# Second batch's last output goes between the first batch's feed-forward chunks, at the end of a two-layer cross-attention kernel

## The chip, the cores and the metric

The program runs on one core of a Trainium2 chip. The metric is the time of one execution in microseconds (us) on the device; lower is better. Five engines have an instruction queue of their own and work through it in order: PE (matrix products and transposes), DVE, ACT and POOL (elementwise work), and SP, which here only issues DMAs. They wait for each other on semaphores.

## The reference, cut to what matters

There are two batches of 512 tokens with 128 features, and two transformer layers, each with self-attention, cross-attention and a feed-forward part. The change touches only the end of the second layer, so only that is shown; everything is in float32 there.

```python
ctx = _attend(q, k, v, None)          # cross-attention, 16 heads of 8
attn = jnp.transpose(ctx, (0, 2, 1, 3)).reshape(B, L, D_MODEL) @ W_cross_out
x = x + attn
nx = _ln(x, ln3_scale, ln3_bias)
ffn = jax.nn.relu(nx @ W1 + b1) @ W2 + b2      # 128 -> 512 -> 128
return x + ffn
```

## The kernel before, in words

Everything lives on the chip: `x` holds 8 blocks of 128 tokens (4 for each batch). The order on every engine is written out by hand. `ps` is the accumulator memory, 8 banks of 128x512.

The last cross-attention goes through the 8 token blocks v = 0 to 7 in a software pipeline. For the last blocks, the steps that matter are: PE multiplies weights with values; ACT copies that product to `ox` (`cross1_ox`, the instruction at L765); PE transposes `ox` (`cross1_oT`, L1257, four transposes); DVE divides by the sums of the softmax and writes `otok` (`cross1_out`, a reciprocal at L1694 and a product at L1696). `ox` and the bank that is transposed into exist once, so block v+1 can be copied when block v is transposed, and transposed when block v is written to `otok`.

Then each batch has its glue. With g = 10 for the first batch and g = 11 for the second: PE transposes the batch's `otok` (`out_T(6)` and `out_T(7)`, L833), ACT copies it (L528), PE multiplies it with `W_cross_out` (`out_proj`, L841, 4 products in 8 passes), DVE adds it to `x` (`residual`, L1361), takes mean and variance (`norm_stats`), POOL takes the power -1/2 (L410), DVE applies the norm (`norm_apply(g)`, L1345), PE transposes (`norm_T(g)`, L810), and ACT scales and shifts into `nT` (`norm_out(g)`, L520).

The feed-forward of batch b is `first_product1(b)`: 4 chunks of 128 hidden features, each one product 128x512 (L1292, two passes each, so 8 in the trace), into 4 banks of its own; `relu(b)`: 4 activations on ACT (L793), one for each chunk; `second_product(b)`: for each of 4 token blocks, 4 products that accumulate over the chunks (L1054, 16 products in 32 passes); then `residual(b)` on DVE, and the DMA that stores the batch. `add_bias` (L1366) adds the last bias to `x`, once `norm_apply` has read it.

Before the change, PE does the whole first product of batch 0, then `out_T(7)` and `out_proj(7)` of batch 1, then the whole second product of batch 0, and only then `norm_T(11)`, which the feed-forward of batch 1 starts from.

Of the kernel before, what the change touches and what calls it, by code (L numbers as in the profile page):

```python
# [31 lines left out]
B, N, M = 2, 512, 77  # L32
H, DH = 16, 8
NB = N // P
F1 = 1024
F2 = 512
NC = F2 // P
# [35 lines left out]
BIASES = ["L0_xattn_a1_bo", "L0_xattn_a2_bo", "L0_xattn_ff_b2", "L1_xattn_b2"]  # L73


def build(nc, ins, out):
    ctx = ExitStack()
    with ctx:
        def sb(name, shape, dt=F32):
            return ctx.enter_context(nc.sbuf_tensor(name, shape, dt))  # L80

        def sem(name):
            return ctx.enter_context(nc.semaphore(name))
# [33 lines left out]
        w2 = sb("w2", [P, NC, P])  # L117
# [107 lines left out]
        f_mm, f_act, f_mul, f_out, g_mm, g_act, g_out = (sem("f_" + n) for n in  # L225
            ["mm", "act", "mul", "out", "mm1", "act1", "out1"])
# [16 lines left out]
        def tok(b):  # L243
            return slice(NB * b, NB * b + NB)

        def feat(b):
            return slice(N * b, N * b + N)

        def glue_banks(stage, b):

            if stage == 0 and b == 1:
                return 7, 7
            if stage == 1:
                return 6 + b, 6 + b
            if stage == 4 and b == 1:
                return 7, 7
            return 4 * b, 4 * b + 1

        def after_attention(g):
            return [1, 2, 4, 5][g // B]  # L260
# [250 lines left out]
        def _(act):  # L511
# [3 lines left out]
            def norm_out(g):  # L515
                s, b = g // B, g % B
                act.wait_ge(ln_T, g + 1)
                if g == 0:
                    act.wait_ge(consts_dve, 1)
                nc.scalar.activation(nT[:, feat(b)], ps[:, glue_banks(s, b)[0], :], ACT.Identity,  # L520
                                     bias=cols[:, 2 * s + 1:2 * s + 2], scale=cols[:, 2 * s:2 * s + 1])\
                    .then_inc(ln_out, 1)

            def out_T(g):
                b = g % B
                bank = glue_banks(after_attention(g), b)[0]
                act.wait_ge(o_T, g + 1)
                nc.scalar.activation(oT[:, feat(b)], ps[:, bank, :], ACT.Copy).then_inc(o_Ts, 1)  # L528
# [127 lines left out]
            for b in range(B):  # L656
                for c in range(NC):
                    n = NC * b + c
# [94 lines left out]
            def cross1_copy(v):  # L753
                if not (isinstance(v, int) and v == 0):
                    act.wait_ge(y_pv, v)
                for k in range(4):
                    act.wait_ge(y_T, 4 * v + k + 1)
                    nc.scalar.activation(xpT1[:, GH * k * P:GH * (k + 1) * P], ps[0:M, 4 + k % 2, :], ACT.Copy)\
                        .then_inc(y_evac, 1)

            def cross1_ox(v):
                act.wait_ge(y_pv, v + 1)
                if not (isinstance(v, int) and v == 0):
                    act.wait_ge(y_oT, v)
                nc.scalar.activation(ox[:], ps[:, 6, :], ACT.Copy).then_inc(y_ox, 1)  # L765
# [18 lines left out]
            out_T(6)  # L784
            cross1_copy(B * NB - 1)
            cross1_ox(B * NB - 2)
            norm_out(10)
            cross1_ox(B * NB - 1)

            def relu(b):  # L790
                for c in range(NC):
                    act.wait_ge(g_mm, NC * b + c + 1)
                    nc.scalar.activation(gg[:, c, feat(b)], ps[:, 4 * b + c, :], ACT.Relu,  # L793
                                         bias=cols[:, COL_B1_1 + c:COL_B1_1 + c + 1]).then_inc(g_act, 1)

            relu(0)
            out_T(7)
            norm_out(11)
            relu(1)


        @block.tensor
        def _(pe):
            mm = nc.tensor.matmul

            def norm_T(g):
                b = g % B
                pe.wait_ge(ln_xhat, g + 1)
                for n in range(NB):
                    t = pe.transpose(ps[:, glue_banks(g // B, b)[0], n * P:(n + 1) * P], xhat[:, NB * b + n, :],  # L810
                                     ident[:])
                t.then_inc(ln_T, 1)
# [10 lines left out]
            def out_T(g):  # L823
                b = g % B
                bank = glue_banks(after_attention(g), b)[0]
                if g < 4:
                    pe.wait_ge(o_tok, g + 1)
                elif g < 6:
                    pe.wait_ge(p_norm, GH * (b + 1))
                else:  # L830
                    pe.wait_ge(y_norm, NB * (b + 1))
                for n in range(NB):
                    t = pe.transpose(ps[:, bank, n * P:(n + 1) * P], otok[:, b, n * P:(n + 1) * P], ident[:])  # L833
                t.then_inc(o_T, 1)

            def out_proj(g, w):
                b = g % B
                bank = glue_banks(after_attention(g), b)[1]
                pe.wait_ge(o_Ts, g + 1)
                for n in range(NB):  # L840
                    t = mm(ps[:, bank, n * P:(n + 1) * P], oT[:, N * b + n * P:N * b + (n + 1) * P], w,  # L841
                           start=True, stop=True)
                t.then_inc(o_wo, 1)
# [204 lines left out]
                    mm(ps[:, 4 * b + 2 * (c % 2) + 1, :], ffw1[:, c * P:(c + 1) * P], nT[:, feat(b)],  # L1048
                       start=True, stop=True).then_inc(f_mm, 1)

            def second_product(b, w):
                for n in range(NB):
                    for c in range(NC):
                        t = mm(ps[:, 4 * b, n * P:(n + 1) * P], gg[:, c, N * b + n * P:N * b + (n + 1) * P], w[:, c, :],  # L1054
                               start=(c == 0), stop=(c == NC - 1))
                return t
# [12 lines left out]
            norm_T(5)  # L1069
            pe.wait_ge(f_mul, NC)  # L1070
            second_product(0, ffw2).then_inc(f_out, 1)
            first_product(1, (0, 1, 2))
            norm_T(6)
            first_product(1, (3,))
            project_qkv(0)
            pe.wait_ge(f_mul, 2 * NC)
            second_product(1, ffw2).then_inc(f_out, 1)

            def max_unit(u):
# [206 lines left out]
                    norm_T(10)  # L1286


            def first_product1(b):
                pe.wait_ge(ln_out, 10 + b + 1)  # L1290
                for c in range(NC):
                    mm(ps[:, 4 * b + c, :], w1[:, c * P:(c + 1) * P], nT[:, feat(b)], start=True, stop=True)\  # L1292
                        .then_inc(g_mm, 1)

            pe.wait_ge(ld["l1b"], 32)
            first_product1(0)
            out_T(7)
            out_proj(7, wsq["L1_xattn_W_cross_out"][:])
            pe.wait_ge(g_act, NC)
            second_product(0, w2).then_inc(g_out, 1)  # L1300
            norm_T(11)
            first_product1(1)
            pe.wait_ge(g_act, 2 * NC)
            second_product(1, w2).then_inc(g_out, 1)

# [2 lines left out]
        def _(dve):  # L1308
# [31 lines left out]
            def norm_apply(g):  # L1340
                b = g % B
                dve.wait_ge(ln_rstd, g + 1)
                for n in range(NB):
                    k = NB * b + n
                    t = ts(xhat[:, k, :], x[:, k, :], mv[:, k, 0:1], rstd[:, k:k + 1], ALU.subtract, ALU.mult)  # L1345
                t.then_inc(ln_xhat, 1)
# [12 lines left out]
            def residual(b, bank_view):  # L1359

                return tt(x[:, tok(b), :], bank_view, x[:, tok(b), :], ALU.add).then_inc(res_ready, 1)  # L1361

            def add_bias(b, name, norms, count):
                dve.wait_ge(ln_xhat, norms)
                bc = bias_bc[name][:].unsqueeze(1).to_broadcast([P, NB, P])
                tt(x[:, tok(b), :], x[:, tok(b), :], bc, ALU.add).then_inc(bias_in, 1)  # L1366
                dve.wait_ge(bias_in, count)
# [324 lines left out]
            def cross1_out(v):  # L1692
                dve.wait_ge(y_oT, v + 1)
                nc.vector.reciprocal(grec4, o4[:, :, :, DH]).then_inc(y_rec, 1)  # L1694
                dve.wait_ge(y_rec, v + 1)
                tt(oflat[:, bass.ds(v * P, P)].rearrange("p (k g e) -> p k g e", k=4, e=DH), o4[:, :, :, 0:DH],  # L1696
                   grec4.unsqueeze(3).to_broadcast([P, 4, GH, DH]), ALU.mult).then_inc(y_norm, 1)
# [20 lines left out]
            norm_stats(10, EPS1)  # L1718
            cross1_out(5)
            norm_apply(10)  # L1720
            add_bias(0, BIASES[3], 11, 7)
            cross1_out(6)
            cross1_out(7)
            dve.wait_ge(o_wo, 8)
            residual(1, ps[:, 5, :])
            norm_stats(11, EPS1)
# [27 lines left out]
```

## Time and profile before

| what | value |
|---|---|
| median of 3 runs | 472.17 us |
| lowest and highest of them | 470.41 and 475.85 us |
| the profiled execution's own time | 472.54 us |
| its span, first to last instruction | 470.7 us |
| mean granted clock of PE, full is 1 | 0.855 |
| busy: PE, DVE, ACT, POOL | 352.2, 324.6, 248.7, 136.9 us |

The busy times are sums over stages that are limited by different engines; the change touches the last 30 us of the span only, and these are read instruction by instruction below. The 1.8 us between the span and the execution's own time lie outside of what the trace shows.

### The profile page before, as it was taken

To read this page: it belongs to the slowest core of one execution; us is meant where nothing else is said; L and a number is where in the kernel's file an instruction comes from. 1 tells how busy PE (TensorE), PEld (TensorE's weight loads), DVE (VectorE), ACT (ScalarE), POOL (GpSimd) and SP (SyncE) were. 2 spreads that over 40 slices of the span, in tenths; PEclk is the share of its full clock that TensorE was granted. 3 is DMA by queue.
4 is the path that set the end of the run, shared out by engine and by line. 5 is a ranking of instruction groups with operands and counts; after the bars stand their busy time and mean duration, and the time that the engine had idled before them with its cause. 6 is when DMAs were issued, how large, how long until landed. Compare 5 with 4: busy or idle time off the path is not lost.

```text
span 470.7 us, 9135 instructions
## 1 busy us (share of the span) xinstructions
PE 352.2 (75%) x3235; PEld 221.2 (47%) x3235; DVE 324.6 (69%) x607; ACT 248.7 (53%) x562; POOL 136.9 (29%) x185
## 2 busy tenths in 40 slices
PE   3778777877677734345689769689989996898676
PEld 2344445555454624235555534344545544566454
DVE  4898999899999688898555658675660307565430
ACT  2486878788768523343324320124558784677332
POOL 4065675587667704135000430000000000000000
PEclk9897988889989555655699989875899999999899
DMA  7319420000000000000000676400000000000001
GB/s 204 117 47 289 149 70 3 1 2 0 2 1 2 1 0 0 1 0 1 0 2 1 156 179 160 99 6 0 1 2 10 1 1 1 1 1 1 1 0 46
DMA packets 16506, 18.41 MB, mean 39 GB/s; under 512 B 1404, under 2 KB 15918, under 8 KB 16174
## 3 DMA queue, kind: packets, MB, share of 16 engines
q1 hardware_dynamic: 16452, 17.89, 14.3%
q8 instruction: 26, 0.43, 0.4%
q14 instruction: 12, 0.10, 0.1%
q10 hardware_dynamic: 16, 0.00, 0.0%
HBM read 9.43 MB, written 3.77 MB: 28 GB/s over the span
## 4 chain that ended last, share of the span: by engine, by line
PE 38%; DVE 33%; issue 15%; ACT 7%; POOL 3%; DVEq 1%; DMA 1%; POOLq 0%; ACTq 0%
DVE nmax L1422 7%; PE ps L1160 4%; PE ps L1145 4%; DVE nm L1595 3%; DVE share L1435 3%; DVE xmax L1513 3%; PE ps L1124 3%; PE ps L815 3%; ACT arena L581 3%; PE ps L1054 2%; PE ps L1100 2%; DVE xhat L1345 2%; DVE xsum L1523 2%; PE ps L908 2%; PE ps L1234 2%
## 5 line engine op out<-in xcount | busy, mean ns | idle before, releaser
L423 POOL TENSOR_SCALAR share<-arena,prec 128x512 f16<-128x512 f32 x128 | 90.0, 703 | 58.2 <-ACT prec L573 51.9
L581 ACT ACTIVATE arena<-ps,nmax 128x512 f32<-128x512 f32 x128 | 86.8, 684 | 32.1 <-DVE nmax L1422 32.0
L1422 DVE TENSOR_REDUCE nmax<-ps 128x2 f32<-128x1024 f32 x64 | 77.8, 1215 | 5.8 <-PE ps L908 5.6
L410 POOL TENSOR_TENSOR rstd<-vareps,neghalf 128x4 f32<-128x4 f32 x12 | 12.1, 1011 | 206.7 <-DVE vareps L1338 206.6
L908 PE MATMUL ps<-k_st,q_st 128*128 128x512 bf16 x128 | 51.6, 434 | 10.4 <-ACT arena L581 9.1
L921 PE MATMUL ps<-ident,share 128*128 128x128 f16 x512 | 46.1, 243 | 4.7 <-POOL share L423 3.7
L921 PEld LDWEIGHTS ps<-ident,share 128*128 128x128 f16 x512 | 38.8, 110 | 15.7 <-issue 7.4
L1435 DVE TENSOR_SCALAR share<-ps 128x1024 bf16<-128x1024 f16 x64 | 43.4, 679 | 2.5 <-PE ps L921 2.4
L1637 DVE TENSOR_REDUCE nm<-ps 128x128 f32 (+1 forms) x64 | 29.1, 489 | 18.0 <-PE ps L1126 17.9
L933 PE MATMUL ps<-vi,share 128*128 128x8 bf16 x512 | 23.4, 169 | 17.9 <-DVE share L1435 17.1
L703 ACT ACTIVATE arena<-ps 128x512 f32<-128x512 f32 x32 | 19.2, 599 | 29.2 <-PE ps L1147 29.0
L1145 PE MATMUL ps<-q_st,k_st 75*128 75x512 bf16 (+3 forms) x128 | 33.4, 327 | 0.4 <-DMA q_st<-scr_m 0.3
L1513 DVE TENSOR_REDUCE xmax<-ps 128x16 f32<-128x1232 f32 x16 | 22.9, 1432 | 12.9 <-PE ps L1224 10.7
L1361 DVE TENSOR_TENSOR x<-ps,x 128x512 f32<-128x512 f32 x12 | 8.3, 689 | 33.4 <-PE ps L841 19.8
L933 PEld LDWEIGHTS ps<-vi,share 128*128 128x128 bf16 x512 | 19.6, 101 | 24.7 <-DVE share L1435 24.1
L1595 DVE TENSOR_REDUCE nm<-ps 128x4 f32<-128x512 f32 (+3 forms) x16 | 23.5, 1489 | 9.7 <-PE ps L1103 9.7
L474 POOL TENSOR_TENSOR arena<-arena,xrec 128x1232 f32<-128x1232 f32 x8 | 18.0, 2247 | 39.7 <-DVE xrec L1529 38.3
L908 PEld LDWEIGHTS ps<-k_st,q_st 128*128 128x128 bf16 x128 | 12.4, 100 | 29.8 <-ACT arena L581 24.6
L1147 PE MATMUL ps<-mask_kq,identb 128*128 128x128 bf16 x128 | 25.7, 234 | 0.0
L581 ACT ACTIVATION_READ_ACCUMULATOR arena<-ps,nmax 128x1 f32 x128 | 25.4, 199 | 0.0
L969 PE MATMUL ps<-ident,x 128*77 128x128 f16 x128 | 15.1, 311 | 12.1 <-ACT x L634 12.1
L520 ACT ACTIVATE nT<-ps,cols 128x512 f32<-128x512 f32 x12 | 9.3, 776 | 27.2 <-PE ps L810 27.2
(194 smaller groups left out, 712.5 us busy)
## 6 DMA issues: line engine op xcount, KB each, us to landing
q_st<-scr_q SPq DMA_DIRECT2D x6, 384.0 KB
k_st<-scr_k SPq DMA_DIRECT2D x6, 384.0 KB
k_st<-zeros SPq DMA_DIRECT2D x1, 2048.0 KB, 12.6
k_st<-zeros SPq DMA_DIRECT2D x1, 1536.0 KB, 8.0
scr_i<-q_st SPq DMA_DIRECT2D x2, 384.0 KB, 2.6
scr_k<-share SPq DMA_DIRECT2D x5, 128.0 KB, 2.3
scr_k<-arena SPq DMA_DIRECT2D x5, 128.0 KB, 8.8
x<-in_x SPq DMA_DIRECT2D x2, 256.0 KB, 3.0
```

Source lines behind the costliest of these rows:

```text
L423: w = pool.tensor_scalar(p16[:, r, j, q, :], pexp[:, r, j, q, :], prec[:, j, q:q + 1], H16, ALU.mult, ALU.add)
L581: nc.scalar.activation(pexp[:, r, j, q, :], ps[:, 2 * j + q, :], ACT.Exp, bias=nmax[:, j, q:q + 1], accum_out=psums[:, j, q:q + 1]).then_i ...
L908: mm(ps[:, 2 * j + q, :], q4[:, b, t, at:at + P], k_z[:, b, t, g, :], start=True, stop=True).then_inc(a_scores, 1)
L921: t = pe.transpose(bank16(4 + j)[:, at:at + P], p16[:, i % 2, j, q, k * P:(k + 1) * P], ident16[:])
L933: t = mm(ps[:, 6 + b, at:at + DH], pT[:, j, q, k, :], vi[:, w:w + DH], start=(k == 0), stop=(k == NB - 1))
L1145: mm(ps[:, bank, at:at + n], k_st[0:ROWS, i * N + k * P:i * N + (k + 1) * P], q_st[0:ROWS, i * N + k * P:(i + 1) * N], start=True, stop=False)
L1147: t = mm(ps[:, bank, at:at + P], identb[:], mask_kq[:], start=False, stop=True)
L1422: nc.vector.tensor_reduce(nmax[:, j, :], ps[:, 2 * j:2 * j + 2, :], AX.X, ALU.max, negate=True)\
L1435: ts(pT[:, j], bank16(4 + j), H16, 255.0, ALU.subtract, ALU.min).then_inc(a_evac, 1)
L1513: nc.vector.tensor_reduce(xmax[:].rearrange("p (k h) -> p k h", k=4), s_view, AX.X, ALU.max)\
L1595: nc.vector.tensor_reduce(nm0[:, q, g, :], ps[:, bank:bank + 4, 0:(q + 1) * P], AX.X, ALU.max, negate=True)\
L1637: nc.vector.tensor_reduce(nmflat[:, bass.ds(i + (NB - 1) * H * b + H * q, 1)], ps[:, q % banks, 0:(q + 1) * P], AX.X, ALU.max, negate=True)\
```

## The change

No instruction's work is changed, and none is added but a repeat of waits. Four orders are changed:

- ACT: the last copy to `ox` goes ahead of `norm_out(10)`; `out_T(7)` goes ahead of the activations of chunks 1 to 3 of batch 0.
- PE: `out_T(7)` goes behind chunk 0 of `first_product1(0)`, and `out_proj(7)` behind chunk 1.
- PE: `norm_T(11)` goes ahead of the last token block of `second_product(0)`.
- DVE: `add_bias(0)` goes behind `cross1_out(6)` and `cross1_out(7)`.

```diff
             cross1_ox(B * NB - 2)
+            cross1_ox(B * NB - 1)
             norm_out(10)
-            cross1_ox(B * NB - 1)
-
-            def relu(b):
-                for c in range(NC):
+
+            def relu(b, chunks):
+                for c in chunks:
...
-            relu(0)
+            relu(0, (0,))
             out_T(7)
+            relu(0, (1, 2, 3))
             norm_out(11)
-            relu(1)
+            relu(1, range(NC))
...
-            def second_product(b, w):
-                for n in range(NB):
+            def second_product(b, w, blocks=range(NB)):
+                for n in blocks:
...
-            def first_product1(b):
+            def first_product1(b, chunks):
                 pe.wait_ge(ln_out, 10 + b + 1)
-                for c in range(NC):
+                for c in chunks:
...
-            first_product1(0)
+            first_product1(0, (0,))
             out_T(7)
+            first_product1(0, (1,))
             out_proj(7, wsq["L1_xattn_W_cross_out"][:])
+            first_product1(0, (2, 3))
             pe.wait_ge(g_act, NC)
-            second_product(0, w2).then_inc(g_out, 1)
+            second_product(0, w2, (0, 1, 2))
             norm_T(11)
-            first_product1(1)
+            second_product(0, w2, (3,)).then_inc(g_out, 1)
+            first_product1(1, range(NC))
...
             norm_apply(10)
-            add_bias(0, BIASES[3], 11, 7)
             cross1_out(6)
             cross1_out(7)
+            add_bias(0, BIASES[3], 11, 7)
```

On PE, the end of the program stands like this before (`ident,xhat` is `norm_T`, `ident,ox` is `cross1_oT`, `nT,w` the first product, `ident,otok` is `out_T`, `w,arena` the second product):

```order
L810 MATMUL ps<-ident,xhat 128x128 x4
L1257 MATMUL ps<-ident,ox 128x128 x4
L1292 MATMUL ps<-nT,w 128x512 x4
L833 MATMUL ps<-ident,otok 128x128 x4
L841 MATMUL ps<-w_L_xattn_W_cross_out,xhat 128x128 x4
L1054 MATMUL ps<-w,arena 128x128 x16
L810 MATMUL ps<-ident,xhat 128x128 x4
L1292 MATMUL ps<-nT,w 128x512 x4
L1054 MATMUL ps<-w,arena 128x128 x16
```

The same place on PE in the changed program, whose lines are numbered one higher there:

```order
L811 MATMUL ps<-ident,xhat 128x128 x4
L1258 MATMUL ps<-ident,ox 128x128 x4
L1293 MATMUL ps<-nT,w 128x512
L834 MATMUL ps<-ident,otok 128x128 x4
L1293 MATMUL ps<-nT,w 128x512
L842 MATMUL ps<-w_L_xattn_W_cross_out,xhat 128x128 x4
L1293 MATMUL ps<-nT,w 128x512 x2
L1055 MATMUL ps<-w,arena 128x128 x12
L811 MATMUL ps<-ident,xhat 128x128 x4
L1055 MATMUL ps<-w,arena 128x128 x4
L1293 MATMUL ps<-nT,w 128x512 x4
L1055 MATMUL ps<-w,arena 128x128 x16
```

The transposes and the out-projection of batch 1 moved up by three and two chunks of the first product of batch 0, and the transposes of its norm by four of the 16 products behind it.

On ACT, what stands there is, as the difference between the two programs (`ox` is the copy, `nT` is `norm_out`, `arena` are the activations, `xhat` the copy of `out_T(7)`):

```order
-L765 ACTIVATE ox<-ps 128x512
-L520 ACTIVATE nT<-ps,cols 128x512
-L765 ACTIVATE ox<-ps 128x512
-L793 ACTIVATE arena<-ps,cols 128x512 x4
-L528 ACTIVATE xhat<-ps 128x512
+L765 ACTIVATE ox<-ps 128x512 x2
+L520 ACTIVATE nT<-ps,cols 128x512
+L793 ACTIVATE arena<-ps,cols 128x512
+L528 ACTIVATE xhat<-ps 128x512
+L793 ACTIVATE arena<-ps,cols 128x512 x3
```

The last copy to `ox` moved ahead of `norm_out(10)`, and the copy behind `out_T(7)` ahead of three activations.

## Rows read from the trace of the kernel before

**Rows 1.** The chain that ended last, 436 to 471 us: start, us, what.

```profile
440.45 1.01 POOL rstd L410
441.46 13.70 issue
455.16 1.05 POOLq L78
...
456.24 1.12 DVE xhat L1345 x4
...
457.41 0.67 PE ps L810 x4
...
458.11 0.79 ACT nT L520
...
458.94 3.71 PE ps L1292 x8
...
462.67 0.69 ACT arena L793
...
463.41 3.85 PE ps L1054 x32
...
467.29 0.69 DVE x L1361
```

**Rows 2.** The timeline: start, us, engine, line, operation; in brackets idle before, releaser.

```profile
451.71 1.16 PE L841 MATMUL ps<-w_L_xattn_W_cross_out,xhat 128*128 128x128 f32 x8 [0.83 <-ACT xhat L528]
...
452.70 3.74 PE L1054 MATMUL ps<-w,arena 128*128 128x128 f32 x32
452.90 0.69 DVE L1361 TENSOR_TENSOR x<-ps,x 128x512 f32<-128x512 f32 x1 [6.49 <-PE ps L841]
```

**Rows 3.** The timeline from 441 to 447 us.

```profile
441.00 0.63 PE L1257 MATMUL ps<-ident,ox 128*128 128x128 f32 x4 [0.53 <-DVE otok L1696]
441.50 1.12 DVE L1345 TENSOR_SCALAR xhat<-x,mv,rstd 128x128 f32<-128x128 f32 x4 [0.64 <-POOL rstd L410]
442.65 0.69 DVE L1366 TENSOR_TENSOR x<-x,bc_L_xattn_b 128x512 f32<-128x512 f32 x1
...
442.67 0.66 PE L810 MATMUL ps<-ident,xhat 128*128 128x128 f32 x4 [1.04 <-DVE xhat L1345]
443.36 0.78 ACT L520 ACTIVATE nT<-ps,cols 128x512 f32<-128x512 f32 x1 [4.11 <-PE ps L810]
443.37 0.26 DVE L1694 RECIPROCAL grec<-ps 128x16 f32<-128x16 f32 x1
...
444.04 0.59 ACT L765 ACTIVATE ox<-ps 128x512 f32<-128x512 f32 x1
...
444.68 1.12 PE L1257 MATMUL ps<-ident,ox 128*128 128x128 f32 x4 [1.36 <-ACT ox L765]
...
445.59 4.85 PE L1292 MATMUL ps<-nT,w 128*128 128x512 f32 x8
445.83 0.26 DVE L1694 RECIPROCAL grec<-ps 128x16 f32<-128x16 f32 x1 [1.88 <-PE ps L1257]
446.13 0.29 DVE L1696 TENSOR_TENSOR otok<-ps,grec 128x128 f32<-128x128 f32 x1
```

**Rows 4.** The timeline, copies and activations of the two batches.

```profile
450.28 0.60 PE L833 MATMUL ps<-ident,otok 128*128 128x128 f32 x4
...
451.07 0.59 ACT L528 ACTIVATE xhat<-ps 128x512 f32<-128x512 f32 x1
...
460.10 0.69 ACT L793 ACTIVATE arena<-ps,cols 128x512 f32<-128x512 f32 x1 [1.22 <-PE ps L1292]
```

**Rows 5.** Busy time in stretches: length; PE, PEld, DVE, ACT, POOL; PE's granted clock; DMA.

```profile
440.47:444.68 4.21, 1.29 (x9) 0.84 (x9) 2.71 (x9) 1.26 (x2) 0.99 (x1) 1.00 0.00 0
444.68:448.10 3.42, 3.42 (x7) 1.92 (x8) 0.55 (x2) 0.56 (x1) 0.00 (x0) 0.50 0.02 5
448.10:450.28 2.18, 2.18 (x6) 0.90 (x5) 0.00 (x0) 1.47 (x3) 0.00 (x0) 1.00 0.00 0
```

## The prediction

> **What bounds the kernel now.** The change touches the last 30 us, so I read the chain that ended last, backwards from the end [rows 1]. The tail is plain: the second batch's norm on DVE (456.24), its transposes on PE (457.41), `norm_out(11)` on ACT (458.11), the first product (458.94), the last activation (462.67), the second product (463.41), the residual (467.29) and the store. Each starts within 0.05 us of the end of the one before; nothing of it is changed. So whatever the change gains or loses is how much earlier or later than 458.94 the first product of batch 1 starts.
>
> Ahead of that the chain loses the thread: 13.70 us of "issue" from 441.46 to 455.16. The timeline fills it. Second: norm 11 waits for `out_proj(7)`, which ended so late that DVE began its residual at 452.90 after 6.49 us without work; from there to the end of the norm's application, 456.24 + 1.12 = 457.36, it is 4.46 us of DVE and POOL in a row [rows 1, 2]. Meanwhile PE did the second product of batch 0, from 452.70 to 456.44, and then idled [rows 2]. Third: `out_proj(7)` was late because PE had the whole first product of batch 0 ahead of it, 4.85 us from 445.59, and that itself was late because it stands behind the last `cross1_oT`, which waited 1.36 us for the copy to `ox` [rows 3]. The copy ran at 444.04 because ACT did `norm_out(10)` first. So the second batch's chain is a row of short waits in which PE does batch 0's products at the wrong time.
>
> **The change part by part.** I rebuild the timeline from 442.62, the end of `norm_apply(10)` (441.50 + 1.12); up to there nothing moves.
>
> *The copy to `ox`, and `add_bias(0)`.* The copy needs the transposes that end at 441.00 + 0.63 = 441.63 [rows 3]. Ahead of `norm_out(10)` it runs from about 441.67 to 442.26, while ACT waits anyway: its row for `norm_out(10)` shows 4.11 us of idle time before it. It costs nothing; that cover would be gone only if the transposes came over a microsecond later. On DVE `cross1_out(6)` no longer stands behind `add_bias(0)` (442.65, 0.69): it takes 0.59 us from its reciprocal to the end of the product (445.83 to 446.42), so it ends near 443.24, before `norm_T(10)` on PE does (442.67 + 0.66 = 443.33). Then the last `cross1_oT` follows directly, 443.34 to 443.97 at 0.63, and `cross1_out(7)` ends at 444.58. `add_bias(0)` goes behind that and ends near 445.3; the next DVE instruction waits for `out_proj(7)`, far later, so it is free.
>
> *Start of the first product.* It needs `norm_out(10)`, done at 443.36 + 0.78 = 444.14, and PE, free at 443.97. With the 0.05 us that the second batch shows between the two (458.11 + 0.79 to 458.94) it starts at 444.19 instead of 445.59: **1.40 us gained**.
>
> *From there to the second product of batch 0.* Before, 445.59 to 452.70 is 7.11 us. In the changed order it is four chunks with the last activation, `out_T(7)` and `out_proj(7)`. The chunks with the activation show their undisturbed price in batch 1: 463.41 - 458.94 = 4.47 [rows 1]. `out_T` adds 0.60 to 0.66 [rows 3, 4], and `out_proj` 452.70 - 451.71 = 0.99 [rows 2]. Do PE and ACT wait for each other in between? Chunk 0 ends near 444.19 + 2 x 0.43 to 0.46 = 445.08 (3.71 us for 8 passes); its activation starts 1.16 us behind the chunk's start (460.10 against 458.94) and ends at 446.04; `out_T(7)` is on PE until 445.74, when `otok` has long been written; its copy on ACT runs behind the activation from 446.04 to 446.63 (0.59); PE does chunk 1 until about 446.63. So `out_proj` starts with a wait of 0 to 0.1 us, which I take as 0.05. Before, this same pair showed 0.83 us of waiting [rows 2], which is now covered by chunk 1. Sum 4.47 + 0.65 + 0.99 + 0.05 = 6.16: **0.95 us gained**, and the second product starts at 450.35. No row shows a product and transposes alternating as here; each of three switches may cost 0 to 0.1 us, by the seamless passage from 445.59 + 4.85 = 450.44 to `out_T` at 450.28 at one end and the 0.99 of `out_proj`, already including one switch, at the other; I take 0.
>
> *`norm_T(11)` within the second product.* `out_proj(7)` starts at 446.68; DVE follows 452.90 - 451.71 = 1.19 us later at 447.87, and the norm is applied 4.46 later, at 452.33. Twelve of 16 products take 3.84 x 3/4 = 2.88 us, so PE arrives at `norm_T(11)` at 453.23, 0.9 us after its data: PE does not wait, and this slack is what has to go before the new wait costs anything. If it does, the last four products of batch 0 and the whole of batch 1 queue behind it on PE. The transposes end 0.69 later for ACT, `norm_out(11)` ends at 454.70, and PE meanwhile does the last four products until 453.23 + 0.66 + 0.96 = 454.85. The first product of batch 1 starts at 454.9 at the latest of the two. From the second product's start that is 4.55 us against 458.94 - 452.70 = 6.24 before: **1.69 us gained**. On DVE the residual of batch 0 now comes at about 455, earlier than before, and its store too, so SP's queue is not delayed.
>
> *Sum.* 1.40 + 0.95 + 1.69 = 4.04 us. From the profiled execution's 472.54 this gives 468.5; that execution lies 0.37 above the median of the runs, so the forecast is 472.17 - 4.04 = **468.1 us**, a gain of 0.86%. I count 1%, 4.7 us, as about the least that a measurement of this kernel tells from no change (its three runs spread by 5.4 us).
>
> **The clock is in the sum.** PE was granted the full clock until 444.68, then 0.50 (1.2 GHz of 2.4) until 448.10; in the 4.21 us before the fall PE was busy for only 1.29, with transposes [rows 5]. The half clock cost the last `cross1_oT` 1.12 - 0.63 = 0.49 and the first product 4.85 - 3.71 = 1.14 [rows 1, 3], together 1.63 of the 4.04. I take it that the fall goes, since from 443.34 the transposes, then chunk 0 from 444.19, close the gap that preceded it.
>
> **The rivals.** *The clock falls all the same.* The idle 1.04 us before `norm_T(10)` remains [rows 3], and between 440.47 and 444.19 PE still has only three sets of transposes, 1.92 us. A half clock for 3.42 us, as before, takes half of the work that PE would do in it, up to 1.7 us: 469.8 us. For it speaks that little changes before 444.19; against it, that PE is busy without a break after it. The Trainium skill (TensorE: Matmul & The Clock Gate, Part 4: PE-mode transpose) speaks for it: the full clock does not engage for transposes, and they do not count as PE work in the same way. The first half of that is not what this trace shows, 0.63 us for four at the full clock and 1.12 at the half [rows 3]; the second half it leaves open, since transposes were all that preceded the fall. A neighbour of this rival: in some executions of the kernel before, the fall may be absent, and then they have 1.63 us less to gain.
>
> *The waits come back in the middle.* ACT's copy of `out_T(7)` now stands behind an activation, and `out_proj(7)` waits for it; if chunk 1 does not cover it, the 0.83 us return, 468.9 us. For it: the two ends above lie within 0.05 us of each other; against: a half clock apart, both sides are priced from rows.
>
> *Slower than before.* PE's work from 444.19 to 454.9 has no slack except about 0.7 us for the last activation of batch 0. If the clock falls early and stays at half through it, the 8 passes take 0.86 each for 0.43 and the rest in like measure (1.12 for 0.63): some 9.5 us more, 477 to 478 us. It decides from 4.04 us on, that is when PE works at the half clock for more than 8.1 us. Against it: before, it rose again after 3.42 us of unbroken work [rows 5], and the changed stretch is no less dense.
>
> *The edit does not do what it says*, because something else holds the first product of batch 1. The order shows all four moves, and every wait that I found is one of those above; I give it nothing beyond the second rival.
>
> **How the numbers follow.** The forecast 0.5; clock falls all the same, or was not down before, 0.33; waits in the middle 0.12; slower 0.05. The forecast's own error, 0.3 us for the switches and the hand-overs, and about 1 us for medians of so noisy a kernel, puts some 0.2 of the chance past 1%; the two middle rivals lie within 1%. Faster by over 1%: 0.22; within 1%: 0.74; slower by over 1%: 0.04. The range goes from 465.9 (the sum, a hand-over or two less, and noise) to 471.4 (469.8 and noise).
>
> **What would show it.** In the changed kernel: first product of batch 0 starting 1.4 us earlier relative to `norm_apply(10)`; a granted clock of 1.00 from there to the end; `out_proj(7)` with under 0.1 us of waiting; `norm_T(11)` on PE without a wait for DVE; 10.7 us from the start of the first product of batch 0 to that of batch 1, for 13.35 before. I am wrong if `norm_T(11)` waits for the norm (DVE's chain then sets the time), or if the half clock appears past 444 us.

## The result, and the profile after

The changed kernel took 465.44 us (median of 4 runs, 463.27 to 467.70), beside 471.90 for the kernel before (4 runs): 0.9865 of its time, 95% interval 0.9821 to 0.9909. The forecast of 468.1 us had the direction and not the size, and the range from 465.9 missed the median by 0.5 us. The profiled execution took 465.88 us, with a span of 464.2.

Where the time went is read in two pieces. I split each span where the first batch's last norm is applied, at the end of the DVE group that answers to 441.50 + 1.12 = 442.62 in [rows 3]. Ahead of that is the **upstream**, in which every engine has the same instructions in both kernels but for the early copy to `ox`, which runs on ACT from 439.55 while it has nothing else to do; behind it is the **tail**. Before: 442.62 and 28.1. After: 439.32 + 1.11 = 440.43 and 464.2 - 440.43 = 23.8. So the tail gave 4.3 us, and 2.2 us of the difference between these two executions arose upstream, where nothing else was changed.

The chain that ended last, of the changed kernel (start, us, what):

```profile
440.49 0.67 PE ps L811 x4
441.16 0.02 issue
441.18 0.79 ACT nT L520
441.97 0.14 issue
442.11 1.10 PE ps L1293 x2
443.20 0.44 PE ps L834 x4
443.64 0.86 PE ps L1293 x2
444.50 1.13 PE ps L842 x8
445.62 1.73 PE ps L1293 x4
447.36 0.02 issue
447.38 0.69 ACT arena L793
448.08 0.04 issue
448.12 2.94 PE ps L1055 x24
451.07 0.44 PE ps L811 x4
451.50 0.89 PE ps L1055 x8
452.40 3.69 PE ps L1293 x8
456.09 0.02 issue
456.11 0.70 ACT arena L793
456.81 0.04 issue
456.85 3.85 PE ps L1055 x32
```

Compare it with [rows 1]: the 13.70 us of "issue" are gone, and PE runs nearly without a break from 442.11 to the end. The norm of batch 1, which stood on the chain before, is nowhere on it now. The only holes that PE has left are two of 0.76 us (447.36 to 448.12 and 456.09 to 456.85), for the last activation of each batch.

The timeline of the changed kernel, at the places of [rows 2 and 3] (start, us, engine, line, operation; idle before and releaser in brackets):

```profile
439.55 0.60 ACT L765 ACTIVATE ox<-ps 128x512 f32<-128x512 f32 x1 [2.48 <-PE ps L1258]
...
441.07 0.63 PE L1258 MATMUL ps<-ident,ox 128*128 128x128 f32 x4
...
444.47 1.16 PE L842 MATMUL ps<-w_L_xattn_W_cross_out,xhat 128*128 128x128 f32 x8
...
449.07 1.11 DVE L1349 TENSOR_SCALAR xhat<-x,mv,rstd 128x128 f32<-128x128 f32 x4 [1.12 <-POOL rstd L410]
...
450.90 0.60 PE L811 MATMUL ps<-ident,xhat 128*128 128x128 f32 x4
451.54 0.78 ACT L520 ACTIVATE nT<-ps,cols 128x512 f32<-128x512 f32 x1 [3.47 <-PE ps L811]
```

The copy to `ox` runs before `norm_out(10)`; the last `cross1_oT` takes 0.63 instead of 1.12; `out_proj(7)` (L842) starts with no idle time of PE before it; the norm is applied at 450.18, and PE comes for it at 450.90 without a wait.

Three stretches of the changed kernel, which answer to [rows 5] (length; PE, PEld, DVE, ACT, POOL; PE's granted clock; DMA):

```profile
438.26:442.11 3.85, 1.88 (x16) 1.29 (x13) 2.30 (x10) 1.37 (x2) 1.01 (x1) 1.00 0.00 0
442.11:445.62 3.51, 3.51 (x17) 2.19 (x18) 0.81 (x2) 1.86 (x3) 0.00 (x0) 1.00 0.00 0
...
448.12:460.70 12.58, 11.79 (x76) 9.17 (x76) 2.50 (x6) 3.52 (x5) 0.92 (x1) 1.00 0.08 22
```

The clock stays at 1.00. Where before PE was busy for 1.29 of 4.21 us and the clock then fell to half, it is busy for 1.88 of 3.85 here, and the clock does not fall.

### The profile page after: what moved, and what is told of

Its sections match the earlier page's. It is cut to its first block, busy times and chain, and to the rows that moved or that the text cites. A ratio compares the mean times of both kernels' runs of the same rounds, so it can differ in the third digit from the quotient of the medians.

```text
span 464.2 us, 9135 instructions
## 1 busy us (share of the span) xinstructions
PE 348.9 (75%) x3235; PEld 219.2 (47%) x3235; DVE 324.1 (70%) x607; ACT 248.3 (53%) x562; POOL 136.5 (29%) x185
## 4 chain that ended last, share of the span: by engine, by line
PE 42%; DVE 32%; issue 12%; ACT 8%; POOL 4%; DVEq 1%; ACTq 0%; POOLq 0%
DVE nmax L1426 7%; PE ps L1161 4%; PE ps L1146 4%; DVE nm L1599 3%; PE ps L1055 3%; PE ps L816 3%; DVE xmax L1517 3%; DVE share L1439 3%; ACT arena L581 3%; PE ps L1125 3%; PE ps L1101 2%; DVE xhat L1349 2%; DVE xsum L1527 2%; PE ps L811 2%; PE ps L1235 2%
## 5 line engine op out<-in xcount | busy, mean ns | idle before, releaser
L909 PE MATMUL ps<-k_st,q_st 128*128 128x512 bf16 x128 | 50.4, 428 | 9.9 <-ACT arena L581 8.4
L922 PE MATMUL ps<-ident,share 128*128 128x128 f16 x512 | 45.0, 239 | 5.2 <-POOL share L423 4.9
L922 PEld LDWEIGHTS ps<-ident,share 128*128 128x128 f16 x512 | 37.7, 108 | 16.3 <-issue 7.0
L1517 DVE TENSOR_REDUCE xmax<-ps 128x16 f32<-128x1232 f32 x16 | 22.9, 1432 | 12.9 <-PE ps L1225 10.7
L1146 PE MATMUL ps<-q_st,k_st 75*128 75x512 bf16 (+3 forms) x128 | 31.3, 310 | 0.3 <-ACT arena L705 0.3
L1148 PE MATMUL ps<-mask_kq,identb 128*128 128x128 bf16 x128 | 24.5, 225 | 0.0
L1522 DVE TENSOR_TENSOR arena<-ps,xmax 128x1232 f32<-128x1232 f32 x16 | 23.1, 1442 | 0.8 <-ACT arena L751 0.3
```

The lines of the kernel that those rows point to most:

```text
L909: mm(ps[:, 2 * j + q, :], q4[:, b, t, at:at + P], k_z[:, b, t, g, :], start=True, stop=True).then_inc(a_scores, 1)
L922: t = pe.transpose(bank16(4 + j)[:, at:at + P], p16[:, i % 2, j, q, k * P:(k + 1) * P], ident16[:])
L1146: mm(ps[:, bank, at:at + n], k_st[0:ROWS, i * N + k * P:i * N + (k + 1) * P], q_st[0:ROWS, i * N + k * P:(i + 1) * N], start=True, stop=False)
L1148: t = mm(ps[:, bank, at:at + P], identb[:], mask_kq[:], start=False, stop=True)
L1517: nc.vector.tensor_reduce(xmax[:].rearrange("p (k h) -> p k h", k=4), s_view, AX.X, ALU.max)\
```

## The experiments

**The changed kernel and the kernel before, once more, unaltered**, against the same runs on one chip.

> The changed kernel once more, unaltered. The span is split at the end of the application of the first batch's last norm on DVE: what comes before is the upstream (442.6 us before, 440.4 after), what follows is the tail (28.1 before, 23.7 after). Theory 1: the change acts on the tail alone, and the rest of the 6.4 us between the medians is scatter of the upstream from one execution to the next. Then the tail is 23.7 again within 0.2, the upstream lies anywhere from 440 to 444, and the gain over five rounds comes nearer to 4.4 us, 467 to 468. Rival: the changed program is also faster upstream. Then the upstream is near 440.4 again and the gain stays near 6.4 us.

> The kernel before, unaltered, as a control. Theory 1: tail 28.1, within the cost of one fall of the clock (26.5 if the clock does not fall in it), upstream anywhere from 439 to 445, ratio to the kernel before 1.000 with an interval of about 0.4% to either side. Rival, that the upstream belongs to the program: upstream 442.6 within 0.5.

The changed kernel: 466.92 us, ratio 0.9876 (0.9823 to 0.9930); tail 23.8, upstream 441.25. The control: 472.23, ratio 0.9997 (0.9959 to 1.0036); tail 28.1, upstream 444.12. The tails repeat to 0.1 us. The upstream of the same program moved by 0.8 and 1.5 us, so its length is not fixed by the program; but the gain came down only to 5.9 us, between the two theories.

**The early copy alone.** Only the order of ACT and of DVE is changed:

```diff
             cross1_ox(B * NB - 2)
+            cross1_ox(B * NB - 1)
             norm_out(10)
-            cross1_ox(B * NB - 1)
...
             norm_apply(10)
-            add_bias(0, BIASES[3], 11, 7)
             cross1_out(6)
             cross1_out(7)
+            add_bias(0, BIASES[3], 11, 7)
```

> From the kernel before, only the earlier copy to ox on ACT and the later add_bias on DVE. Theory: first product of batch 0 starts 1.4 us earlier and the clock stays at full, so that out_proj(7) ends 2.5 us earlier and the tail is 25.6. Rival: the clock falls all the same, the tail is 26.7.

469.0 us; tail 25.7, as the theory said. Its timeline:

```profile
442.22 0.63 PE L1257 MATMUL ps<-ident,ox 128*128 128x128 f32 x4
...
443.25 3.67 PE L1292 MATMUL ps<-nT,w 128*128 128x512 f32 x8 [0.41 <-ACT nT L520]
...
449.19 3.74 PE L1054 MATMUL ps<-w,arena 128*128 128x128 f32 x32
```

The first product takes 3.67 for 4.85 before, and the clock did not fall. From the end of the norm's application (441.59) the second product of batch 0 starts after 7.60 us, for 10.08 before. In the changed kernel it is 448.12 - 440.43 = 7.69: moving `out_T(7)` and `out_proj(7)` between the chunks brings the second product of batch 0 no earlier at all. What it brings earlier is the norm of batch 1.

**The interleaving alone.** From the changed kernel, these two orders and that of `norm_T(11)` are put back:

```diff
             cross1_ox(B * NB - 2)
-            cross1_ox(B * NB - 1)
             norm_out(10)
+            cross1_ox(B * NB - 1)
...
-            second_product(0, w2, (0, 1, 2))
+            second_product(0, w2).then_inc(g_out, 1)
             norm_T(11)
-            second_product(0, w2, (3,)).then_inc(g_out, 1)
...
+            add_bias(0, BIASES[3], 11, 7)
             cross1_out(6)
             cross1_out(7)
-            add_bias(0, BIASES[3], 11, 7)
```

> From the kernel before, only out_T(7) behind chunk 0 and out_proj(7) behind chunk 1, with norm_T(11) behind the whole second product. Theory: the norm of batch 1 is then ready before the second product of batch 0 ends, the first product starts late as before, the clock falls as before, and the tail is 27.4: this part alone is worth only 0.7 us. Rival, that the three parts add up as the terms of the sum do: 27.1 or less.

470.97 us; tail 27.0, which misses the theory's 27.4 and lies on the rival's side. The timeline tells why the rival's reason is wrong all the same:

```profile
445.22 1.91 PE L1293 MATMUL ps<-nT,w 128*128 128x512 f32 x2
...
449.57 1.88 PE L1293 MATMUL ps<-nT,w 128*128 128x512 f32 x4
...
452.23 3.84 PE L1055 MATMUL ps<-w,arena 128*128 128x128 f32 x32 [0.78 <-ACT arena L793]
```

The second product starts 9.99 us after the norm, for 10.08 before. The 0.83 us of waiting for ACT's copy [rows 2] are covered, but the wait for the last activation, 0.78, which `out_T(7)` and `out_proj(7)` had covered before, takes their place. The 1.1 us that it gains lie behind the second product: `norm_T(11)` follows at once instead of waiting 0.97.

**`norm_T(11)` within the second product, alone.**

```diff
-            second_product(0, w2).then_inc(g_out, 1)
+            second_product(0, w2, (0, 1, 2))
             norm_T(11)
+            second_product(0, w2, (3,)).then_inc(g_out, 1)
```

> From the kernel before, only norm_T(11) ahead of the last token block of the second product. Theory: the norm of batch 1 is not ready there (it ends 4.66 us after the second product starts, of which three blocks take 2.9), so PE waits some 1.8 us with the last block queued behind, and the tail is 28.2, 0.1 longer than before. Rival, that the part is worth its term of the sum alone: 26.4.

472.26 us; tail 28.0. PE waits, and four products queue behind the wait:

```profile
457.22 0.66 PE L810 MATMUL ps<-ident,xhat 128*128 128x128 f32 x4 [1.86 <-DVE xhat L1346]
...
457.71 1.06 PE L1054 MATMUL ps<-w,arena 128*128 128x128 f32 x8
...
458.75 0.30 PEld L1292 LDWEIGHTS ps<-nT,w 128*128 128x128 f32 x2 [0.17 <-ACT nT L520]
```

1.86 us, 1.8 expected; alone this part gains nothing.

**`norm_T(11)` behind the second product, all else changed.**

```diff
-            second_product(0, w2, (0, 1, 2))
+            second_product(0, w2).then_inc(g_out, 1)
             norm_T(11)
-            second_product(0, w2, (3,)).then_inc(g_out, 1)
```

> From the changed kernel, with norm_T(11) put back behind the whole second product. Theory: the wait of norm, ACT and first product comes back whole, 1.1 us, tail 24.8. Rival, the term of the sum: 1.7 us, 25.4.

465.93 us; tail 24.6, 0.9 longer than in the changed kernel (1.1 expected, and the term of the sum excluded). The wait for norm and ACT stands in its timeline:

```profile
450.87 0.60 PE L811 MATMUL ps<-ident,xhat 128*128 128x128 f32 x4
452.34 3.70 PE L1293 MATMUL ps<-nT,w 128*128 128x512 f32 x8 [0.87 <-ACT nT L520]
```

**The clock, with fillers in the kernel before.**

```diff
+                if v == B * NB + 2:
+                    keep_busy(5)
                 if v >= 3:
                     cross1_oT(v - 3)
                 if v == B * NB + 1:
+                    keep_busy(3)
                     norm_T(10)
```

> From the kernel before, with filler products (3 ahead of norm_T(10), 5 ahead of the last cross1_oT, into a bank that is written anew before it is read again; their result is not used) that keep PE busy in its idle time. Theory: the clock stays at full through the first product of batch 0, and the tail is 26.5, 1.6 shorter than before. Rival: the clock falls all the same, or the fillers delay as much as they save: 28 or more.

472.63 us; tail 28.1, the rival's number. The stretches:

```profile
440.47:444.70 4.23, 2.99 (x18) 1.56 (x16) 2.74 (x9) 1.27 (x2) 1.01 (x1) 1.00 0.00 0
444.70:449.00 4.30, 4.29 (x16) 2.33 (x16) 0.55 (x2) 2.23 (x4) 0.00 (x0) 1.00 0.00 0
458.00:461.41 3.41, 3.41 (x5) 1.37 (x5) 0.00 (x0) 1.37 (x2) 0.00 (x0) 0.50 0.27 77
```

With PE busy for 2.99 of the 4.23 us instead of 1.29, the clock did not fall there, and the first product of batch 1 started 14.66 us behind the norm instead of 16.32: 1.66 gained, 1.6 expected. Then the clock fell at 458.00, at the start of that product, and took it back. So the fall at the first product of batch 0 costs 1.66 us. That the fall would come back at another place of the tail was not expected.

**The second product by chunks**, to fill the two holes that are left.

```diff
-            pe.wait_ge(g_act, NC)
-            second_product(0, w2, (0, 1, 2))
+            def second_by_chunk(b, chunks):
+                for c in chunks:
+                    pe.wait_ge(g_act, NC * b + c + 1)
+                    for n in range(NB):
+                        t = mm(ps[:, 4 * b, n * P:(n + 1) * P], gg[:, c, N * b + n * P:N * b + (n + 1) * P], w2[:, c, :],
+                               start=(c == 0 and n == 0), stop=(c == NC - 1), skip_group_check=True)
+                return t
+
+            second_by_chunk(0, (0, 1, 2))
             norm_T(11)
-            second_product(0, w2, (3,)).then_inc(g_out, 1)
+            second_by_chunk(0, (3,)).then_inc(g_out, 1)
             first_product1(1, range(NC))
-            pe.wait_ge(g_act, 2 * NC)
-            second_product(1, w2).then_inc(g_out, 1)
+            second_by_chunk(1, range(NC)).then_inc(g_out, 1)
```

> From the changed kernel, the second product in another order: all token blocks of one chunk of hidden features before the next chunk, so that PE waits for one activation at a time; norm_T(11) goes ahead of the last chunk. Theory: the 0.78 us that PE waits for the last activation is filled in both batches, tail 22.2, 1.5 us less than in the changed kernel. Rival: the same activation then ends last in another place, or the accumulation over four blocks at a time costs as much: 23.5 or more.

463.90 us, ratio 0.9841 (0.9809 to 0.9873). The tail was 23.1 in its trace, between the theory's 22.2 and the rival's 23.5, and part of that lies outside of the edit: the clock fell at the start of the first product, as the last `cross1_oT` in its timeline and then the stretch show.

```profile
437.90 1.09 PE L1258 MATMUL ps<-ident,ox 128*128 128x128 f32 x4
```

```profile
437.83:441.24 3.41, 3.41 (x11) 1.91 (x10) 1.15 (x3) 0.99 (x2) 0.00 (x0) 0.50 0.02 5
```

So the fall can still come with the early copy. It did not in the four traces of the unaltered changed kernel. Up to there the two programs are the same, and PE had done just as much: here are the 3.42 us ahead of this fall, and then the same place in the changed kernel, where the clock stayed at 1.00.

```profile
434.41:437.83 3.42, 1.86 (x36) 1.28 (x26) 2.57 (x13) 0.60 (x1) 1.01 (x1) 1.00 0.00 0
```

```profile
437.59:441.01 3.42, 1.86 (x36) 1.28 (x25) 2.57 (x13) 0.60 (x1) 1.01 (x1) 1.00 0.02 5
```

**The same with three fillers**, **the early copy alone, timed**, and both kernels once more.

```diff
                 if v == B * NB + 1:
+                    keep_busy(3)
                     norm_T(10)
```

> From the version with the second product by chunks, with three filler products in PE's idle time ahead of norm_T(10); their result is not used. Theory: the fall of the clock that its trace showed at the start of the first product is gone, tail 21.5 for 23.1, and the median some 0 to 1.6 us below the 463.9 of the version without the fillers. Rival: the clock falls all the same or the fillers delay norm_T(10), tail 23 or more.

> The early copy and late add_bias alone, timed in rounds. Its tail is 2.4 us shorter than before by its first trace. Theory 1, that only the tail counts and the rest is scatter of the upstream: 2.4 us faster, ratio 0.995, the interval reaching from 0.991 to 0.999. Rival, that any program with a full clock in the tail also gets a shorter upstream by about 1.6: 4.0 us faster, ratio 0.9915.

> The kernel before, unaltered, one more look. Theory: tail 28.1 with one fall of the clock in it, and upstream anywhere from 439 to 445. Rival, that the tail varies as much as the upstream does: a second fall in it, 29.7, or none, 26.5.

> The changed kernel, unaltered, one more look. Theory: tail 23.7 at the full clock, upstream anywhere from 438 to 444. Rival: the clock falls at the start of the first product in this execution and the tail is 25.3.

With fillers: 465.95 us, ratio 0.9881 (0.9853 to 0.9909), tail 22.1 at the full clock; the theory's 21.5 is missed by 0.6, and its median is above, not below, that of the version without. That the fillers kept the clock up is not shown: the version without them has the same tail of 22.1 at the full clock in its second trace, below. The early copy alone: 469.26, ratio 0.9954 (0.9926 to 0.9982), as theory 1 had it; the rival's 0.9915 lies outside. The two kernels once more: tails 27.9 and 23.7, upstreams 440.80 and 440.70. This is the one pair in which the upstreams agree; the two executions took 470.49 and 466.29 us, 4.20 apart, just as their tails. Of each, the norms of batch 0 and batch 1, the kernel before first; they start 14.51 and 9.74 us apart:

```profile
439.69 1.11 DVE L1345 TENSOR_SCALAR xhat<-x,mv,rstd 128x128 f32<-128x128 f32 x4 [0.64 <-POOL rstd L410]
454.20 1.12 DVE L1345 TENSOR_SCALAR xhat<-x,mv,rstd 128x128 f32<-128x128 f32 x4 [1.12 <-POOL rstd L410]
```

```profile
439.59 1.11 DVE L1349 TENSOR_SCALAR xhat<-x,mv,rstd 128x128 f32<-128x128 f32 x4 [0.64 <-POOL rstd L410]
449.33 1.12 DVE L1349 TENSOR_SCALAR xhat<-x,mv,rstd 128x128 f32<-128x128 f32 x4 [1.12 <-POOL rstd L410]
```

**Three kernels timed against each other**, for the part of the gain that the tail does not hold.

> The changed kernel, unaltered. Theory 1, that only the tail counts: 4.3 us faster, ratio 0.991, tail 23.7. Rival, that the changed program is faster upstream too: 5.9 us, ratio 0.9875.

> The version with the second product by chunks, without fillers, unaltered. Theory 1: 5.0 us faster where the clock falls at the start of the first product, 6.2 where it does not; ratio 0.987 to 0.989; tail 23.1 or 21.9. Rival: 8 us, ratio 0.983.

> The kernel before, unaltered, as the control of this group. Both theories: ratio 1.000 within 0.4%, tail 28.0 within 0.2. If this control itself comes out 1 us or more away from the other runs of the same kernel, then 1 us is what these comparisons cannot tell from nothing.

The changed kernel: 466.85, ratio 0.9894 (0.9857 to 0.9931), tail 23.7. By chunks: 464.91, ratio 0.9867 (0.9830 to 0.9903), tail 22.1 at the full clock. The control: 1.0008 (0.9977 to 1.0039), tail 28.1. The second ratio lies nearer to theory 1 than to the rival (0.987 against 0.983), the first about halfway (0.991 against 0.9875), and neither interval excludes the rival. That the chunks do what they are meant to is read from the waits of PE, here those in the changed kernel from 440.4 us on that bear on it, and then those in the version by chunks in its tail (waited for; us in total, times, longest):

```profile
PE ps L1055 <- ACT arena L793: 1.6, 2, 0.8
PE ps L811 <- DVE xhat L1349: 1.0, 1, 1.0
```

```profile
PE ps L811 <- DVE xhat L1355: 1.3, 2, 1.0
```

```profile
451.43 0.66 PE L811 MATMUL ps<-ident,xhat 128*128 128x128 f32 x4 [0.22 <-DVE xhat L1355]
...
456.50 3.73 PE L1306 MATMUL ps<-w,arena 128*128 128x128 f32 x32
```

The two waits for the activation are gone; a new one of 0.22 us, for the norm of batch 1, has joined the wait for the norm of batch 0. This version has the shortest tail of all, by 1.7 us against the changed kernel.

## Why the prediction was right in kind and wrong in size

**The tail.** Measured from the norm's application, the first product of batch 1 started after 16.32 us before and 452.37 - 440.43 = 11.94 after: 4.38 gained, 4.04 forecast. Every sign under "What would show it" came in kind, the last with 10.26 us for the 10.7 forecast. By term:

- *Start of the first product*: 2.97 to 1.68, 1.29 for 1.40. The copy, `add_bias(0)` and the last `cross1_oT` went as written; PE began 0.14 after `norm_out(10)` instead of 0.05.
- *From there to the second product*: 7.11 to 6.01, 1.10 for 0.95. The sum was near, and one sentence beside it misleads: it credits the covered 0.83 us wait, and does not say that the 4.47 holds the wait for the last activation, which before was covered by `out_T(7)` and `out_proj(7)`. The experiments with one part each show that the two nearly cancel, and that the term is the clock's 1.14 us.
- *`norm_T(11)` within the second product*: 6.24 to 4.25, 1.99 for 1.69. Most of the surplus is that four transposes cost PE 0.44 us of its chain between products, not the 0.66 that they take alone. And the term is not one edit's: put back by itself, `norm_T(11)` costs 0.9; the rest comes from the interleaving, which lets `out_proj(7)` and with it the norm of batch 1 come early. The slack was 450.90 - 450.18 = 0.7 us, for the 0.9 forecast, and what comes without it the experiment with that part alone shows: 1.86 us of waiting and no gain.

So the parts are worth 2.4, 1.1 and 0.05 us of tail when each is made alone, 3.6 by adding them up, and 4.3 when all three are made.

**The clock.** That the fall goes with the early copy was right in nine of ten traces of kernels that have it; in the six traces of kernels without it, and without fillers, the fall was there each time. The reason given, that PE is busy without a break from there on, is not the whole of it. The first rival, that it falls all the same, is what the first trace of the version by chunks shows, at a cost of 23.1 - 22.1 = 1.0 us, less than the 1.7 I priced, and PE had been just as busy ahead of it, 1.86 of 3.42 us, as in the changed kernel. What did differ is when the clock had last risen: 129.1 us ahead of the end of the norm's application there (at 308.12), 110.5 to 111.3 us ahead of it in the other sixteen traces. Whether that decides where a fall lands, no run here tests. What the Trainium skill says for that rival (TensorE: Matmul & The Clock Gate, Part 4: PE-mode transpose), that transposes do not count as PE work in the same way, is not settled by it: the 3.42 us ahead of that fall held the same transposes, and the same 1.86 us of busy PE, as the same place in the changed kernel, where the clock did not fall.

**The step that failed is the last, "How the numbers follow".** The mechanism held; what failed is how the sum was carried to the time of a whole execution, with "about 1 us" for the medians and a range that ended at 465.9. The 2.7 us between the forecast's 468.1 and the measured 465.44 have four parts. The tail gave 0.3 more than the 4.04 of the sum, above all in the term of `norm_T(11)`, 1.99 for 1.69. The 472.17 that the sum starts from lies 0.4 above the mean of the kernel before. The first four runs of the changed kernel, 465.44 in the median, lie 0.9 below its mean. And 1.1 us stand outside of the tail (below), where the prediction had nothing ("up to there nothing moves"); between the two profiled executions it was 2.2.

The means are those of all 17 timed runs of the changed kernel, 466.3 us, and of 65 runs of the kernel before, taken beside them and beside the other kernels, 471.8 (the 25 runs of it as a control: 471.7): 5.5 us, with a standard error of 0.4 (1.5 and 1.8 us of spread over the roots of 17 and 65). By the same spreads, a median of three runs of the one less a median of four of the other scatters by some 1.6 us (an estimate: 1.25 times the spread over the root of the runs), for the 1 us put in. The chance of 0.22 for faster by over 1% came from the same sum and the same scatter, and was too small for the same reasons.

Where a large part of the scatter comes from is visible. In the 17 traces of all kernels the upstream took from 437.2 to 444.1 us with the same instructions, but for the early copy and a few fillers. Around 320 us, the first trace of the kernel before, which has the most time at half clock there, and then the first of the version by chunks, which has the least and the shortest upstream:

```profile
314.98:332.05 17.07, 16.25 (x83) 8.24 (x81) 7.97 (x17) 7.12 (x14) 0.00 (x0) 0.50 0.00 0
```

```profile
308.12:325.19 17.07, 13.95 (x114) 7.71 (x113) 13.13 (x30) 6.97 (x15) 0.00 (x0) 1.00 0.00 1
```

The one is at half clock for 17.07 us, the other not at all. The two executions stood level ahead of it (they begin the same DVE group, BATCH_NORM_STATS2, at 262.86 and 262.83) and 5.35 us apart behind it (371.67 and 366.32), which is all that separates their upstreams, 442.62 and 437.25. It is not the only such place: the longest upstream, the 444.12 of the first control, was already 1.8 us behind these two at 264.65.

**What stays open.** Between the 5.5 us of all runs and the 4.2 to 4.4 us of the tails are about 1.1 us, over two and a half standard errors. The pair with equal upstreams, the timed early copy (2.1 us by the means, 2.4 by the tail) and the version with fillers (5.8 and 6.0) speak for no effect outside of the tail; the first timing of the version by chunks (8.0 and 5.0) speaks against, and its second (6.4 and 6.0) for neither. The mean upstream of four traces of each kernel, 442.0 and 441.0, is too uncertain to speak. So are the mean granted clocks of the runs: by 2 x (1 - clock) x span, the time at half clock was 131.3 us in the mean of 86 executions of the kernel before and 127.2 in 17 of the changed one, 4.1 us apart with a standard error of 1.7, nearer to one fall of 3.4 us [rows 5] than to two. Whether the changed program is favoured upstream by how the clock's falls happen to land, or the kernel before pays for a second fall in executions without a trace (as it did with fillers, at 458.00), no run here tells apart.

## What to carry to other kernels

Several short reorderings along one chain are not to be priced one by one: the early copy was worth its 2.4 us alone, but the interleaving alone met the 0.87 us wait for ACT that moving `norm_T(11)` fills, and `norm_T(11)` moved ahead of its data is worth nothing until its data come early. For a wait that an edit covers, find the wait that the moved work itself was covering. And where one piece of the same code varies by several us between executions, split the span at a landmark ahead of the change: at the same clock the tails of one kernel repeat to 0.2 us (27.9 to 28.1, 23.7 to 23.8) where the spans of the kernel before differ by 3.7, and the range for a whole run has to be made from the latter.

## What the runs showed of the hardware that was not expected

- A fall of the clock followed PE idling in pieces of at most 1.36 us, where it was busy for 1.29 of 4.21 us [rows 3, 5].
- What PE did just ahead does not decide alone. Behind the same 1.86 of 3.42 us the clock fell in one trace and stayed up in another (434.41:437.83 and 437.59:441.01, above). With fillers in the kernel before, it fell at 458.00, behind 3.42 us in which PE was busy for 1.58; the unaltered kernel before has the same 1.58 ahead of its 458.94 and kept the full clock.
- Four transposes between products cost PE 0.44 us of its chain, and 0.60 to 0.66 by their own rows.
- A second product's 32 passes take 3.84 us where they start behind a wait (452.23, the interleaving alone) and 3.73 or 3.74 where they follow other work of PE, and that both with the four groups side by side in one bank (3.73, by chunks) and one group after the other (3.74, [rows 2]). The order by chunks gains by the waits that it fills and not by the products themselves.
